# How many stores may be open at once in the second half of a convolution block

## The edit

The constant that says how many stores may be open is changed. Stores 15 and 16 keep four open, stores 17 to 20 keep three. Stores 21 to 24, which had two, have three; stores 25 to 31, which had six, have three. Nothing else is changed, and the bytes and the computation are the same.

```diff
 SEEDS_AHEAD = 2
 STORES_BEHIND_LOADS = 6
 STORES_OUT = 6
-LEVELLING = [(range(15, 17), 4), (range(17, 21), 3), (range(21, 25), 2)]
+LEVELLING = [(range(15, 17), 4), (range(17, 32), 3)]
```

## The computation

```python
h = group_conv1x1(x, w1, b1)                       # 8 groups, 512 -> 128
h = jax.nn.relu(bn(h, bn1_g, bn1_b, bn1_m, bn1_v))
h = channel_shuffle(h, G)
h = bn(depthwise3x3(h, dw_w, dw_b), bn2_g, bn2_b, bn2_m, bn2_v)
h = bn(h, bn3_g, bn3_b, bn3_m, bn3_v)
h = bn(group_conv1x1(h, w2, b2), bn4_g, bn4_b, bn4_m, bn4_v)   # 8 groups, 128 -> 512
return jax.nn.relu(x + h)
```

## Baseline

| | |
|---|---|
| median of 3 runs | 157.0 us (156.71 to 157.81) |
| the profiled execution's own time | 158.6 us |
| its span on the slowest core (core 2) | 156.9 us |
| spans of the eight cores | 155.0 to 156.9 us |
| VectorE busy | 132.1 us (84%) |
| TensorE busy | 127.8 us (81%) |
| ScalarE busy | 127.1 us (81%) |
| DMA, share of 16 engines' span | 96.4% |
| HBM read, written | 25.81 MB, 25.69 MB |

### Its profile

One profiled execution on the slowest core, in us unless ns is written; L12 is line 12 of the kernel. 1 busy time (PEld: TensorE's weight loads), 2 busy tenths in 40 slices (PEclk: granted clock), 3 DMA queues, 4 the chain that ended last, 5 costly groups with the idle time before them and its releaser, 6 DMA issues.

```text
span 156.9 us, 1731 instructions; the slowest of 8 cores (155.0 to 156.9 us)
## 1 busy us (share of the span) xinstructions
PE 127.8 (81%) x528; PEld 54.0 (34%) x528; DVE 132.1 (84%) x172; ACT 127.1 (81%) x172; POOL 8.3 (5%) x30
## 2 busy tenths in 40 slices
PE   6270887999999999999999998999995959899200
PEld 2010342333434434344435333345342524543000
DVE  0619779999999999999999999999999999994300
ACT  3015188999999999999999999999998989999000
POOL 4286000000000000000000000000000000000000
PEclk9999999999999999999999999999999999999975
DMA  3999999999999999999999999999999988899995
GB/s 79 251 325 326 333 323 320 342 340 351 317 338 307 352 330 359 336 326 336 315 381 416 339 353 347 349 350 335 352 347 338 346 322 344 341 371 341 344 350 190
DMA packets 7353, 51.61 MB, mean 329 GB/s; under 512 B 816, under 2 KB 944, under 8 KB 5552
## 3 DMA queue, kind: packets, MB, share of 16 engines
q1 hardware_dynamic: 7344, 51.50, 96.4%
HBM read 25.81 MB, written 25.69 MB: 328 GB/s over the span
## 4 chain that ended last, share of the span: by engine, by line
DVE 57%; issue 16%; DMA 9%; PE 6%; ACT 4%; SPq 1%; DVEq 0%
DVE s_sb L419 55%; DMA x_sb<-x 9%; PE ps L489 4%; DVE s_sb L407 2%; PE ps L476 2%; ACT x_sb L349 1%; ACT ps L343 1%; ACT s_sb L333 1%; ACT r_sb L322 1%; SPq L236 1%; DVE x_sb L455 0%; SPq L246 0%; DVEq L426 0%
## 5 line engine op out<-in xcount | busy, mean ns | idle before, releaser
L419 DVE SCALAR_TENSOR_TENSOR s_sb<-r_sb,const_sb,s_sb 128x770 f32<-128x770 f32 (+7 forms) x144 | 123.2, 922 | 3.6 <-ACT r_sb L322 1.6
L489 PE MATMUL ps<-s_sb,w_sb 128*128 128x392 f32 x256 | 96.5, 511 | 8.5 <-DVE s_sb L419 5.1
L489 PEld LDWEIGHTS ps<-s_sb,w_sb 128*128 128x128 f32 x256 | 44.5, 189 | 60.7 <-ACT ps L343 22.4
L343 ACT ACTIVATE ps<-x_sb,work_sb 128x784 f32<-128x784 f32 (+1 forms) x72 | 64.5, 898 | 0.8 <-POOL work_sb L304 0.8
L349 ACT ACTIVATE x_sb<-ps 128x784 f32<-128x784 f32 (+1 forms) x68 | 53.5, 814 | 2.0 <-PE ps L489 1.9
L476 PE MATMUL ps<-x_sb,const_sb 128*32 128x392 f32 x256 | 27.5, 544 | 8.4 <-DMA x_sb<-x 8.4
L322 ACT ACTIVATE r_sb<-ps,work_sb 128x784 f32<-128x784 f32 (+1 forms) x18 | 17.5, 974 | 12.4 <-PE ps L476 12.4
L476 PEld LDWEIGHTS ps<-x_sb,const_sb 128*32 128x32 f32 x256 | 6.8, 114 | 26.5 <-issue 18.5
L333 ACT ACTIVATE s_sb<-r_sb,work_sb,const_sb 128x784 f32<-128x784 f32 (+1 forms) x11 | 11.4, 1033 | 0.1
L407 DVE TENSOR_SCALAR s_sb<-r_sb,const_sb,work_sb 128x784 f32<-128x784 f32 (+1 forms) x7 | 4.5, 637 | 4.3 <-ACT r_sb L322 4.3
L496 PE MATMUL ps<-s_sb 1*128 1x512 bf16 x8 | 3.6, 626 | 1.4 <-POOL s_sb L273 1.4
(11 more groups left out here) (29 smaller groups left out, 6.4 us busy)
## 6 DMA issues: line engine op xcount, KB each, us to landing
out<-x_sb SPq DMA_DIRECT2D x32, 784.0 KB, 9.6
x_sb<-x SPq DMA_DIRECT2D x14, 1568.0 KB, 41.0
x_sb<-x SPq DMA_DIRECT2D x4, 784.0 KB, 26.3
const_sb<-consts SPq DMA_DIRECT2D x1, 117.5 KB, 2.8
```

What stands on the lines that cost most here:

```text
L343: nc.scalar.activation(pair(t), by_bank(on_chip(c, k, k + 1)), ACT.Identity, bias=bias4[:, k:k + 1]).then_inc(seeded, 1)
L419: nc.vector.scalar_tensor_tensor(dst, rows(r_rows(lo + dr, hi + dr), dc), tap_column(dr, dc), dst, ALU.mult, ALU.add).then_inc(done, 1)
L489: last = nc.tensor.matmul(bank(t, h), w2_sb[:, k * P:(k + 1) * P], s_rows(top, top + HALF_ROWS), start=False, stop=True, skip_group_check= ...
```

## Forecast, written ahead of the run

The prediction took the store stream on the DMA engines to bound the time once the loads are over. A gain of 0.4 us and a loss of 0.6 us summed to +0.2 us, so 157.2 us, range 156.2 to 158.3.

## Timing with the edit

New time over old: 1.0027, so close to no change.

The changed kernel took 157.68 us (median of 22 runs) against 157.17 us for the kernel before (22 runs, beside them). The ratio is 1.0027, with a 95% interval of 1.0015 to 1.0039: slower by 0.4 to 0.5 us, a small difference but a real one. Two of the changed kernel's runs (161.01 and 161.85 us), in which two cores of one die showed a clock of 0.84 and ran longer, count in its median but not in the ratio.

The account below looks back on a forecast made before the run.

Parts of the forecast that it names:

- DMA sets the end, and only idle time and unevenness can move it: Tail after the loads: the store stream bounds the time, DMA share 1.01 to 1.03, about 2.3 us per 0.80 MB store.
- The step to two open leaves a gap, worth 0.3 to 0.4 us after what is repaid: Core 2, 128 to 140 us: idle engine time of 1.1 and 0.4 us, partly repaid at 390 GB/s; gain 0.3 to 0.4.
- The lag of the slowest engine grows, priced at 0.6 us: End of core 2: slowest engine some 1.3 us behind the mean; without two open the lag grows, costing 0.6 us.
- Three open keep the queue covered: Stores with three open: landings of 6.2 to 6.9 us are three times the 2.3 us one store takes.
- The other way: the lag doesn't grow and the gaps close in full, 155.5 us: Strongest opposite case, all cores: 1.5 us off, to 155.5 us; faster by over 1% was given 0.07.

## Review

### Why the prediction was right

The forecast was 157.2 us, 156.2 to 158.3, with no change over 1% the likeliest and the sign a small loss. Measured were 157.68 us against 157.17, ratio 1.0027 (1.0015 to 1.0039). The sign and the range came out, and the time stayed within 1%. The forecast was the sum of a gain (-0.4 us, a gap in the transfers closed) and a loss (+0.6 us, a slower last engine). Both terms are there in the runs, larger than forecast: about -0.5 and +0.9 us. That the sum came so near the measured 0.4 to 0.5 us is in part luck, as both were sized too small and the errors partly cancel.

**The main cause.** A store has landed when the last of the sixteen DMA engines has written its part. With two stores open the engines ahead wait for the ones behind: from store 20 to store 24 the landings of one store draw together from 2.6 to 0.8 us (1.0 us already at store 21, the first with two open), and they stay near 1 us to the end. The change gives this up, and the sixteen landings stay 3 us apart; at the last store the last engine lies 1.56 us behind the mean of the sixteen (the lag), against 0.66 us. That is the cost, and it is shown by runs with other numbers of stores open. Three open at stores 21 to 24, with six behind, cost as much as the whole change (1.0031, interval 1.0014 to 1.0048). Three in place of six in the tail alone gave 1.001 (0.9991 to 1.003), with a lag of 0.65 us. Six open everywhere, with no engine kept waiting by the queue up to 148 us in its slowest core, were slowest of all (1.0069, 1.0045 to 1.0093), with a lag of 2.00 us. The changed kernel's head with two open behind it, from store 25 to the end, brought the lag to 0.29 us and the time below that of before (0.9977, 0.9962 to 0.9993).

**"DMA sets the end, and only idle time and unevenness can move it."** Held. Compute was over by 148 us in the profiles of both kernels, and on core 2 neither of the last two stores waited for data after the change (2.3 us each before).

**"The step to two open leaves a gap, worth 0.3 to 0.4 us after what is repaid."** The gap closed: the DMA share in 128 to 132 us rose from 0.72 to 0.97 in the same core. The size was somewhat low. The mean of the last store's sixteen landings came 0.95 us earlier (153.31 us against 154.26 in a second profile of the kernel before), but 0.42 us of that was there at store 19, ahead of any difference between the kernels. The 0.53 us behind it are the gain, or 1.0 us if the first profile of the kernel before is taken. The forecast took it from one core and three windows of that first profile.

**"The lag of the slowest engine grows, priced at 0.6 us."** The direction and the mechanism held; measured in the landings the lag grew by 0.90 us (1.56 less 0.66). The starting point was misread as well: the forecast put the slowest engine of core 2 at 1.3 us behind the mean, worked out from the busy share of the last window, while its landings say 0.5 us (156.38 against 155.85). The forecast set the mean end of the packets against the time of the last landing, which there comes 0.5 us after the last packet has ended (155.89), so it overstates the lag.

**"Three open keep the queue covered."** This step failed. The shares fell to 0.92 in 132 to 136 and in 144 to 148 us on core 2, and to 0.91 in 148 to 152 us on core 6. It was read from landing times that were three times 2.3 us, and that is enough only for engines that stand together: in the run with three open behind the stretch of two, core 6 kept 1.01 to 1.03 from 136 to 152 us.

**"The other way: the lag doesn't grow and the gaps close in full, 155.5 us."** The gap did close, but the lag grew, and that alone is more than the gap gave.

**What stays open.** The last landings themselves, means over the cores of one profiled execution (154.87 us after, 154.92 before), don't show the loss. Counted from the mean landing of store 19 they do, by 0.37 us (0.90 of lag less 0.53 of gain); but the two profiles of the kernel before differ by 0.28 us in the same measure, so the terms are known no better than that. The slowest core counts, and a part of the cost or gain may lie between the cores. With three open at stores 21 to 24 and six behind, the loss is within them: over the runs the mean span of the eight cores is 155.57 us against 155.15, and the slowest lies 0.70 us above the mean against 0.64. With six open everywhere the mean is 155.94 us, and the slowest lies 0.99 us above it. With two open from store 25 on, the smaller part of the gain is within the cores (155.25 us against 155.41), and the larger between them (0.56 us above the mean against 0.83), which the lag does not explain. Whether the step to two for a single store would do as much as four stores of it was not run, and why single engines fall behind was not tried.

### What to carry to other kernels

Where a transfer-bound kernel ends with a stream of stores, look at the spread of the engines' landings, not only at the busy share: a full share up to the end can hide engines that are microseconds apart. A short stretch with fewer transfers open, late in the stream, draws them together; here its hole of about 1 us of engine time was worth its price, and running from store 25 to the last it did no worse than at stores 21 to 24. How many open transfers keep the engines fed depends on how far apart they stand, so a queue depth should be judged with the spread it meets.

### What the runs showed of the hardware

- The sixteen engines that share every store stand several microseconds apart under a deep queue: with six open, in the mean of eight cores, 3.1 us already at store 0, 3.7 us at store 15 and 4.5 us at store 24, and 6.4 us at most in one core. They come together by themselves only a little as the stream runs dry (3.5 us at the last store). Three open from store 17 to the end hold the spread near 3.2 us but don't remove it; the step from three to two takes it to 1 us within one store.
- Stores that were issued with two open lost less than their idle share. In the kernel with two open from store 21 to the end, core 6 was busy 0.84 to 0.94 of the time from 136 to 152 us and the kernel was not slower (0.9991, 0.9974 to 1.0007). Behind a hole the rate rises above the steady 350 GB/s: 390 GB/s in one core before, 399 in the one with two open in the tail. The Trainium skill ("DMA: Bandwidth & Descriptors", section "Bandwidth") states about 358 GB/s for each core when both cores of an HBM domain stream; the steady 345 to 353 GB/s of core 2 here lie just under it. The windows right behind a hole lie above it: with two open from store 25 on, each of the eight cores moved 369 to 399 GB/s in its own 140 to 144 us, so for such a short stretch the measurement holds and not the page's figure.
